# Early-fusion layer: weight preparation moved from the first turns to the last, own step lists for the first and last turns, maxima over two units

## The diff under test

1. The transfers of the last MLP's weights are issued when the last element has left FRONT (`h0_done` at B), into the room that FRONT used. Their scaling, rounding, transposing and keeping become named steps of the last two turns; the transposes use banks 6 and 7.
2. Turns -1 to 2 and 15 to 18 no longer use the common order: each engine has a list for the first four (HEAD) and one for the last (TAIL), with `step.element` tokens. The loop is as before. Among others, the W1 and W2 products of element 14 stand between the score products of element 15, and the `busy` calls there are gone, but for 25 matmuls at the end; `busy(40)` behind the first maximum is `busy(24)`.
3. The constants come in two groups, the first products wait for three of them only; exp of the mixing weights and the turn of Wgk1 are steps of the head. The transfers of the second element's input come earlier.
4. The maximum of the hidden values is taken in pieces of two units behind every second unit, in place of five and six.
5. In the output stage VectorE adds the 77-token part, which GpSimd did.

```diff
-MX_AT = (5, 5)
+NM = (NU + 1) // 2
+HEAD_PE = (
+    "gk1_turn kv0.0 kv1.0 q.0 den.0 xt.0 num.0 h0.0 kv0.1 kv1.1 q.1 den.1 num.1 ut.0 xt.1 lo.0 z01.0 h0.1 v01.0 v2.0 q0.0 "
+    "kv0.2 k0.0 q1.0 k1.0 g0.0 ktr.0 g1.0 U.0 sc0.0 q.2 va0.0 sc1.0 kv1.2 va1.0 sc2.0 ut.1 va2.0 den.2 ms0.0 lo.1 num.2 "
...
+TAIL_PE = (
+    "U.14 sc0.14 va0.14 sc1.14 va1.14 sc2.14 ut.15 va2.14 lo.15 ms0.14 z01.15 ms1.14 v01.15 v2.15 q0.15 wo2.14 wo01.14 "
+    "q1.15 k0.15 k1.15 g0.15 g1.15 ktr.15 u2t.14 U.15 sc0.15 w10.14 va0.15 sc1.15 w11.14 va1.15 sc2.15 w12.14 va2.15 ms0.15 "
+    "w13.14 ms1.15 gate_turn w14.14 w15.14 wo01.15 wo2.15 w2a.14 w2b.14 u2t.15 w2c.14 w10.15 w11.15 w12.15 w13.15 w14.15 "
+    "w15.15 down_turn w2a.15 w2b.15 w2c.15 up_turn busy25 ").split()
...
+TAIL_DVE = (
+    "S.14 zn.13 at0.14 sta1.15 at1.14 u.15 at2.14 scales_gu scales_d ex.14 scales_inv ow0.14 ow1.14 og.14 scan.15 dec.15 "
+    "x1.14 qt0.15 qt1.15 sta2.14 kt0.15 kt1.15 u2.14 zmx.13 S.15 at0.15 up_over at1.15 gate_over egc.15 at2.15 down_over "
+    "ow0.15 gate_round lk0.14 down_round ex.15 ow1.15 og.15 rest_round gate_keep lk1.14 lk2.14 x1.15 sta2.15 u2.15 add.14 "
+    "lk0.15 lk1.15 sta3.14 lk2.15 up_round down_keep zn.14 zmx.14 add.15 sta3.15 up_keep zn.15 zmx.15 ").split()
...
-            for k in range(-1, LOOPED[0]):
-                turn(0, k)
+            listed(head)
             with eng.Fori(0, (LOOPED[1] - LOOPED[0]) // 2) as i:
                 turn(i, LOOPED[0])
                 turn(i, LOOPED[0] + 1)
-            for k in range(LOOPED[1], B + 3):
-                turn(0, k)
+            listed(tail)
...
-            ffn(raw_g[:, 0:FC, :], A["w_gate"][0:FC * P, :].rearrange("(a p) b -> p a b", p=P))
...
+            sp.wait_ge(h0_done, B)
+            ffn(raw_g[:, 0:FC, :], A["w_gate"][0:FC * P, :].rearrange("(a p) b -> p a b", p=P))
...
-            pe.wait_ge(const_ready, 16 * N_CONST)
-            pe.wait_ge(prep_act, 3)
-            pe.wait_ge(prep_pool, 2)
...
+            pe.wait_ge(first_ready, 16 * N_FIRST)
+            pe.wait_ge(prep_dve, 1)
...
-            layers(pe, steps, ORDER_PE, {(B, "va0"): busy(8), (B, "sc2"): busy(3), (B, "va2"): busy(3), (B, "ms1"): busy(3),
-                                         (B, "wo2"): busy(14), (B, "u2t"): busy(24), (B, "w10"): busy(5), (-1, "h0"): late_in, (0, "ut"): weights_in, (0, "g1"): turn_up(qb, 6), (0, "end"): turn_rest})
...
+            alone["busy25"] = busy_0(25)
+            layers(pe, steps, ORDER_PE, HEAD_PE, TAIL_PE, alone)
...
             across(1)
-            busy(40)()
+            busy(24)()
...
-            layers(dve, steps, ORDER_DVE, {
-                (-1, "sta0"): late_in, (-1, "end"): row_scales, (0, "sta1"): over_rows((0,)), (0, "scan"): over_rows((1, 2)),
-                (0, "qt0"): round_weights, (0, "egc"): keep_up(wgT, 0), (0, "end"): keep_rest})
+            layers(dve, steps, ORDER_DVE, HEAD_DVE, TAIL_DVE, {
+                "ew_mask": ew_mask, "at0.0": late_in, "scales_gu": scales_gu, "scales_d": scales_d, "scales_inv": scales_inv,
+                "gate_over": rows_over(0, raw_g), "up_over": rows_over(1, raw_u), "down_over": rows_over(2, raw_d),
+                "gate_round": gate_round, "down_round": down_round, "rest_round": rest_round, "up_round": up_round,
+                "gate_keep": up_keep(wgT, 2), "down_keep": down_keep, "up_keep": up_keep(wuT, 4)})
...
-                    if u == MX_AT[0]:
-                        largest(i, 0, 0, MX_AT[1])
-                largest(i, 1, MX_AT[1], NU)
+                    if u and u % 2 == 0:
+                        largest(i, u // 2 - 1, u - 2, u)
+                largest(i, NM - 1, NU - 1, NU)
...
                 bank = PS[4 * par + 2 * b:4 * par + 2 * b + 2]
+                tt(otmp[b][0:TXT, 2, :], bank[1][0:TXT, 0:D], sdrow[0:TXT, :], ALU.mult).then_inc(oe_ready, 1)
                 tt(otmp[b][:, 0:2, :], bank[0][:].rearrange("p (a b) -> p a b", a=2),
-                   sdrow[:].unsqueeze(1).to_broadcast([P, 2, D]), ALU.mult)
-                tt(otmp[b][0:TXT, 2, :], bank[1][0:TXT, 0:D], sdrow[0:TXT, :], ALU.mult).then_inc(ot_ready, 1)
+                   sdrow[:].unsqueeze(1).to_broadcast([P, 2, D]), ALU.mult).then_inc(ot_ready, 1)
+                dve.wait_ge(oe_ready, j + 1)
+                dve.wait_ge(out_done[b], i * 32 + 32)
+                tt(outbuf[b][0:TXT, 2, :], otmp[b][0:TXT, 2, :], h2[0:TXT, j, 2, :], ALU.add).then_inc(oh_ready, 1)
...
-                    pool.wait_ge(ot_ready, j + 5)
+                    pool.wait_ge(oh_ready, j + 1)
                     pool.wait_ge(out_done[b], i * 32 + 32)
-                    g.tensor_tensor(outbuf[b][:, 0:2, :], otmp[b][:, 0:2, :], h2[:, j, 0:2, :], ALU.add)
-                    g.tensor_tensor(outbuf[b][0:TXT, 2, :], otmp[b][0:TXT, 2, :], h2[0:TXT, j, 2, :],
+                    g.tensor_tensor(outbuf[b][:, 0:2, :], otmp[b][:, 0:2, :], h2[:, j, 0:2, :],
                                     ALU.add).then_inc(of_ready, 1)
```

More of the change, by code:

```diff
@@ L63 @@
     "r3>> r1> xb> r2> xh> r0> hg> ").split()
+HEAD_PE = (
[5 rows of a table added]
+    "w2c.1 g0.2 ktr.2 g1.2 ").split()
+TAIL_PE = (
[3 rows of a table added]
+    "w15.15 down_turn w2a.15 w2b.15 w2c.15 up_turn busy25 ").split()
+HEAD_ACT = (
[3 rows of a table added]
+    "sq0.1 sq1.1 xo.3 lm0.1 lm1.1 X.1 xn.2 zl.2 zab0.2 zab1.2 zex.2 ").split()
+TAIL_ACT = (
[3 rows of a table added]
+    "hs2.14 xn2.15 hl0.15 hl1.15 hl2.15 hs0.15 hl3.15 hs1.15 hl4.15 hl5.15 hs2.15 ").split()
+HEAD_DVE = (
[4 rows of a table added]
+    "qt0.2 lk0.1 lk1.1 qt1.2 nm0.3 zmx.0 lk2.1 kt0.2 kt1.2 add.1 sta3.1 egc.2 ").split()
+TAIL_DVE = (
[3 rows of a table added]
+    "lk0.15 lk1.15 sta3.14 lk2.15 up_round down_keep zn.14 zmx.14 add.15 sta3.15 up_keep zn.15 zmx.15 ").split()
+HEAD_POOL = (
+    "r0.0 hg.0 r1.0 r0.1 hg.1 r1.1 xb.0 r2.0 r0.2 xb.1 xh.0 hg.2 ").split()
+TAIL_POOL = (
+    "r3.12 r1.14 r2.13 xh.13 r0.15 hg.15 r3.13 r1.15 xb.14 xb.15 r2.14 xh.14 r2.15 xh.15 r3.14 r3.15 ").split()
 def fusion_layer(nc, A, out):
@@ L157, in fusion_layer @@
         y = work([P, 2, L])
+        front_end = used[0]
         mixer = Slot()
@@ L355, in fusion_layer @@
         of_ready = sem("of_ready")
+        oe_ready = sem("oe_ready")
+        oh_ready = sem("oh_ready")
         amax_ready = sem("amax_ready")
@@ L364, in fusion_layer, with layers, listed @@
         MX, MY = PS[6], PS[7]
-        def layers(eng, steps, order, extra=None):
-            extra = extra or {}
+        def layers(eng, steps, order, head, tail, alone):
+            def listed(tokens):
+                for token in tokens:
+                    if token in alone:
+                        alone[token]()
+                    name, _, at = token.partition(".")
+                    if not at:
+                        continue
+                    j = int(at)
+                    steps[name](slots[j % 2], BANKS[j % 2], j, j // 2, j % 2)
             def turn(i, k):
-                for token in order + ["end"]:
+                for token in order:
                     name = token.rstrip(">")
[L372 to L375, removed]
                     n = k - STAGE[name] - token.count(">")
-                    if isinstance(i, int) and not 0 <= i * 2 + n < B:
-                        continue
                     steps[name](slots[n % 2], BANKS[n % 2], i * 2 + n, i + n // 2, n % 2)
-            for k in range(-1, LOOPED[0]):
-                turn(0, k)
+            listed(head)
             with eng.Fori(0, (LOOPED[1] - LOOPED[0]) // 2) as i:
@@ L409, in fusion_layer @@
         raw_k1 = raw(at + 3 * L, D, rows=16)
-        at = slots[1].raw_at
         n_gu = (FC + 1) * D
[L412 to L417, removed]
+        raw_g, raw_u = raw(0, n_gu, FC + 1), raw(n_gu, n_gu, FC + 1)
+        raw_d = raw(2 * n_gu, 2 * FF, 2)
+        at = 2 * n_gu + 2 * FF
+        qb = wdT[:]
+        qd = wuT[:]
+        qu = raw(at, n_gu // 2).bitcast(BF16).rearrange("p (a b) -> p a b", a=FC + 1)
+        dg = raw(at + n_gu // 2, 2 * P, 2)
+        assert at + n_gu // 2 + 2 * P <= front_end
         @block.sync
@@ L426, in late, with first @@
                 sp.dma_start(dst, src, allow_slow_non_contiguous=slow).then_inc(late_ready, 16)
[L428 to L439, removed]
+            def first(dst, src):
+                sp.dma_start(dst, src).then_inc(first_ready, 16)
             def weight_(dst, n):
@@ L444, in ffn @@
                 sp.dma_start(dst, src).then_inc(ffn_ready, 16)
-            late(causal[:], A["causal"])
-            for c in range(8):
-                late(Wgk2[16 * c:16 * c + 16, :], A["Wgk2"][:, (c // 4) * P:(c // 4 + 1) * P])
+            sp.dma_start(xs[0][0:C, :], A["x"][0:C, :]).then_inc(x_ready[0], 16)
+            first(w_kv, A["w_kv"])
+            sp.dma_start(x2s[0], A["x2"][0:P, :].rearrange("p (m l) -> p m l", m=KC)).then_inc(x_ready[0], 16)
+            first(w_q, A["w_q"])
+            first(bq[:, 0:1], A["bq"])
```

(160 more changed lines are left out.)

39 lines of the change are left out of this document (19 added, 20 removed), and 13 rows, old and new, of tables (HEAD_ACT, HEAD_DVE, HEAD_PE, TAIL_ACT).

## What the kernel has to compute

```python
h = tok(x)                                   # ew = exp(w_bias * mask); num / den mix; layernorm
h = concatenate([h, txt], axis=1)            # (16, 333, 256)
h = h + attn(layernorm(h))                   # gated scan, rmsnorm, Wo, then W1 (256x768), leaky relu squared, W2
h = h + ffn(layernorm(h))

def ffn(x):                                  # QMAX = 127
    xq = act_fake_quant(x, clip_x)           # one scale: max |x| over ALL elements
    gate = xq @ weight_fake_quant(w_gate).T  # 704 x 256, one scale per row of the weight
    up = xq @ weight_fake_quant(w_up).T
    hq = act_fake_quant(silu(gate) * up, clip_down)   # again one max over all elements
    return hq @ weight_fake_quant(w_down).T
```

## Where the time went without the edit

| | |
|---|---|
| median of 3 runs | 998.67 us (993.41 to 998.89) |
| profiled execution | 999.68 us, span 997.9 us |
| busy share of the span | TensorE 89%, VectorE 65%, ScalarE 47%, GpSimd 27% |
| first 12.5 us: TensorE busy, granted clock | 2.27 us, 1.00 |
| 12.5 to 37.5 us: TensorE busy, DMA rate | 12.09 us, 228 and 301 GB/s |
| 150 to 650 us (loop): TensorE busy | 489.82 us |
| 725 to 825 us: TensorE busy | 84.93 us, useless matmuls among them |
| 850 to 900 us (gate and up): TensorE, VectorE, ScalarE busy | 34.58, 41.81, 40.05 us |

### One profiled run, no edit

How to read it: one execution, slowest core, us unless ns; L and a number is a source line. 1 busy time by engine, 2 the same in 40 slices (tenths; PEclk the granted TensorE clock), 3 DMA queues, 4 the chain that set the end, 5 groups by cost and what they waited for, 6 DMA issues and landing times. The chain is left out here.

```text
span 997.9 us, 15382 instructions
## 1 busy us (share of the span) xinstructions
PE 891.6 (89%) x5246; PEld 628.1 (63%) x5246; DVE 651.5 (65%) x1626; ACT 471.8 (47%) x880; POOL 272.6 (27%) x239
## 2 busy tenths in 40 slices
PE   4479999999999999999999999999979977666886
PEld 3357777676777777777767677777756443333353
DVE  3656576767676665767676767666555434888595
ACT  1132544454454535354445445453535136887691
POOL 2211222212213222122221221221211103664087
PEclk9788999999999999999999999999979999999897
DMA  6500000000000000000000000000000000000023
GB/s 163 170 0 2 25 1 25 1 25 25 1 24 0 24 0 24 0 24 0 24 3 21 24 0 24 0 24 0 3 1 1 1 1 0 1 0 1 1 96 122
DMA packets 18972, 22.05 MB, mean 22 GB/s; under 512 B 3853, under 2 KB 15358, under 8 KB 18942
## 3 DMA queue, kind: packets, MB, share of 16 engines
q1 hardware_dynamic: 18942, 21.66, 7.6%
HBM read 16.20 MB, written 5.46 MB: 22 GB/s over the span
## 5 line engine op out<-in xcount | busy, mean ns | idle before, releaser
L1409 POOL TENSOR_TENSOR arena<-arena,poolc 128x3 f32<-128x3 f32 (+1 forms) x48 | 50.6, 1054 | 455.3 <-DVE arena L1118 455.3
L742 PE MATMUL bank<-wts,arena 128*128 128x256 f32 (+1 forms) x576 | 127.0, 380 | 0.7 <-ACT arena L965 0.7
L623 PE MATMUL bank<-arena,wts 128*128 128x333 f32 x384 | 123.6, 453 | 4.3 <-DVE arena L1184 4.3
L742 PEld LDWEIGHTS bank<-wts,arena 128*128 128x128 f32 (+1 forms) x576 | 101.4, 176 | 25.2 <-issue 1.2
L731 PE MATMUL bank<-arena,wts 128*128 128x333 f32 x384 | 112.0, 447 | 1.3 <-ACT arena L958 0.2
L731 PEld LDWEIGHTS bank<-arena,wts 128*128 128x128 f32 x384 | 71.5, 190 | 41.7 <-ACT arena L958 9.7
L650 PE MATMUL bank<-wts,arena 128*128 128x256 f32 x384 | 90.4, 385 | 1.9 <-ACT arena L897 1.1
L623 PEld LDWEIGHTS bank<-arena,wts 128*128 128x128 f32 x384 | 71.5, 193 | 31.3 <-DVE arena L1184 4.9
L650 PEld LDWEIGHTS bank<-wts,arena 128*128 128x128 f32 x384 | 71.5, 190 | 20.8 <-issue 8.6
L1267 DVE TENSOR_TENSOR h<-bank,arena 128x256 f32 (+3 forms) x48 | 17.3, 416 | 89.7 <-PE bank L742 89.7
L965 ACT ACTIVATE arena<-bank,b1c 128x333 f32<-128x333 f32 x96 | 49.7, 534 | 39.1 <-PE bank L731 39.1
(11 more groups left out here) (182 smaller groups left out, 1756.7 us busy)
## 6 DMA issues: line engine op xcount, KB each, us to landing
arena<-in_x SPq DMA_DIRECT2D x32, 256.0 KB, 3.5
out<-wts SPq DMA_DIRECT2D x16, 256.0 KB
wts<-in_W SPq DMA_DIRECT2D x2, 768.0 KB, 8.6
arena<-in_txt SPq DMA_DIRECT2D x16, 77.0 KB
out<-wts SPq DMA_DIRECT2D x16, 77.0 KB
arena<-in_w_down SPq DMA_DIRECT2D x1, 704.0 KB, 8.1
arena<-in_w_gate SPq DMA_DIRECT2D x1, 640.0 KB, 5.9
arena<-in_w_up SPq DMA_DIRECT2D x1, 640.0 KB, 4.9
```

Of the source, the lines that this page charges most:

```text
L623: last = mm(bk[b][:, 0:T], W[:, k, m * P:(m + 1) * P], w.xn[:, k, 0:T], start=(k == 0), stop=(k == KC - 1))
L742: last = mm(bk[2 - t][0:n, 0:D], w.hid[:, k, t0:t0 + n], W2[:, k, :], start=(k == 0), stop=(k == MC - 1), skip_group_check=True)
L1409: g.tensor_tensor(w.rs[:, 0, 0:n], w.pw[:, 0, 0:n], poolc[:, 0:n], ALU.pow).then_inc(sem_r, 1)
```

## Forecast, written ahead of the run

The prediction took TensorE to bind in the loop, unchanged at 46.4 us a turn, with gains only before and behind it: 18 + 9 + 3 + 5 + 4 = 39 us, so 960 us, range 942 to 979.

## Measured

New time over old: 0.9529, so faster.

The kernel after takes 949.28 us (median of 4 runs, 947.91 to 950.79), the kernel before 996.34 us beside it (993.41 to 998.89). The ratio is 0.9529, with a 95% interval of 0.949 to 0.9568. The profiled execution took 948.16 us, span 946.4 us. All runs told here are fast ones but one: in the session of the experiments the kernel before took 997.53 to 999.86 us in six runs (median 998.7) and 1019.6 us in a seventh, a slow one at a lower granted clock, which the ratios leave out.

What follows compares the result with a forecast made beforehand.

Steps and rivals of the forecast that it cites:

- the sum said 39: Whole kernel: gains of 18 (head), 9 (tail), 3 (useless matmuls), 5 (gate and up) and 4 us (output) add to 39.
- up to U of element 14 (18 forecast): Head: U of element 0 near 58 us instead of 75.82, and so the loop 18 us earlier.
- from there to the first maximum (9): Tail: net 9 us gained, from about 13 us less waiting, with the weights' preparation now on VectorE's queue there.
- The wait for the weights' transfers and VectorE's work in element 0's chain: Head: TensorE's 9.35 us wait before element 1's q product goes, and some 5 us of VectorE scaling and rounding.
- An earlier first product and the lists of the first turns: Head: an earlier first product gives about 4 us more.
- Element 15's projections ahead of element 14's W1 and W2: Tail: element 15's FIRST no longer waits for element 14's W1 and W2 products, about 13 us less.
- The preparation in its new place: Tail: about 15 us of weight preparation on VectorE's queue, partly in its idle time; the tail's net gain is 9 us.
- The useless matmuls behind the first maximum: Behind the first maximum: 40 useless matmuls of 11.52 us become 24, quantizing the first pair then bounds; 3 us gained.
- Maxima in shorter pieces: Gate and up stage: shorter pieces stall the products less, and the last one is shorter; 5 us gained over the stage.
- Output stage: Output: GpSimd loses half its instructions, VectorE gains a small one per element and a transfer wait; 4 us gained.

## Afterwards

### Why the time fell by 47 us, and the sum said 39

Two things made most of it, and each was undone or done alone. The main one is that the last MLP's weight preparation is gone from the first turns: the kernel before with only that left out took 975.22 us against 998.7, and U of element 14 (U is an element's last step before its attention scores; the hardware loop ends about there) started 23.3 us earlier, at 702.46 us instead of 725.77. The other is the order of the last turns, which runs element 15's projections ahead of element 14's W1 and W2 products: the new kernel with the old order there took 969.38 us against 949.28, and 17.0 of these 20 us lie in the stretches that the order touches. From the kernel before to the kernel after these stretches, U of element 14 to the first maximum, fell by less, from 93.91 to 81.45 us; the new kernel with the old order takes 98.45 us there, with the preparation among its steps.

The prediction had both mechanisms and gave both too little: 960 us was forecast, 949.28 measured. By traces the span fell by 51.5 us, from 997.9 to 946.4: 25.6 up to U of element 14 (18 forecast), 12.5 from there to the first maximum (9), 6.3 to the first gate product (3), 2.4 to the second maximum (5) and 4.7 behind it (4). The medians differ by 47.1, as the profiled execution of the kernel before was one of its longer ones (999.68 us).

**The wait for the weights' transfers and VectorE's work in element 0's chain: 9.35 + 5 us were forecast, 23.3 us measured.** This term failed by its size. Between the kernel before and the same kernel without the preparation, element 1's q product starts 9.4 us earlier (39.86 and 30.50 us): the wait was right. Another 9.9 us are gained from there to U of element 0 (75.82 and 56.52 us), where 5 were forecast, and 4.1 us between U of element 0 and U of element 1 (50.26 and 46.20 us), where nothing was forecast. From there to U of element 14 both kernels take the same time within 0.1 us. VectorE's timeline of the kernel before shows the part that was seen, the wait for the last transfer and the two big reductions behind it, and the parts that stand later in the chain:

```profile
34.02 3.41 DVE L1056 TENSOR_REDUCE gsc<-arena 128x6 f32<-128x1536 f32 x2 [5.89 <-DMA arena<-in_w_down]
37.39 0.06 DVE L1057 MEMSET gsc<- 128x6 f32 x1
37.48 1.62 DVE L1059 TENSOR_REDUCE gsc<-arena 128x2 f32<-128x1408 f32 x1
...
59.28 2.62 DVE L1078 TENSOR_SCALAR arena<-arena 128x1536 bf16<-128x1536 f32 x3
```

What was left out shows on TensorE. Its timeline of the kernel before has the transposes of the weights in front of U of element 0, which starts at 75.82 us:

```profile
62.84 4.81 PE L623 MATMUL bank<-arena,wts 128*128 128x333 f32 x8 [4.32 <-DVE arena L1184]
67.44 0.73 PE L659 MATMUL bank<-ident,arena 128*128 128x128 f32 x4
68.00 1.09 PE L521 MATMUL bank<-identb,arena 128*128 128x128 bf16 x12
69.03 1.39 PE L623 MATMUL bank<-arena,wts 128*128 128x333 f32 x4
70.25 1.09 PE L521 MATMUL bank<-identb,arena 128*128 128x128 bf16 x12
72.79 0.91 PE L532 MATMUL bank<-identb,arena 128*128 128x128 bf16 x11 [1.45 <-DVE wuT L1088]
```

From 70.25 us to the next element's product at 74.23 us TensorE does nothing but this work of the preparation and a wait of 1.45 us for VectorE's copies; and the eight products behind the 4.32 us wait take 4.81 us, where the same eight take 2.51 us in the kernel before without the preparation. The windows say why (busy us of PE, PEld, DVE, ACT and POOL, granted clock, DMA share, GB/s). They give, for the kernel before:

```profile
25.00:37.50 12.50, 2.84 (x20) 2.28 (x18) 4.78 (x11) 1.68 (x4) 2.91 (x3) 0.71 1.00 301
37.50:50.00 12.50, 8.96 (x40) 6.53 (x41) 10.93 (x26) 2.88 (x6) 3.27 (x4) 0.75 0.15 36
50.00:62.50 12.50, 8.51 (x36) 5.86 (x34) 8.98 (x25) 5.68 (x12) 0.00 (x0) 0.93 0.00 1
62.50:75.00 12.50, 10.72 (x63) 7.56 (x64) 5.66 (x19) 3.25 (x7) 2.89 (x3) 0.77 0.01 1
75.00:87.50 12.50, 12.50 (x88) 9.66 (x87) 6.33 (x27) 2.89 (x6) 0.91 (x1) 0.61 0.00 1
...
12.50:75.00 62.50, 40.29 (x194) 29.86 (x194) 35.92 (x83) 15.84 (x33) 9.07 (x10) 0.83 0.40 113
```

and for the same kernel without the preparation:

```profile
25.00:37.50 12.50, 7.83 (x47) 6.27 (x46) 7.41 (x26) 3.66 (x8) 6.01 (x7) 1.00 0.49 147
...
75.00:87.50 12.50, 12.43 (x53) 8.54 (x52) 8.52 (x23) 7.30 (x15) 3.17 (x2) 1.00 0.21 47
...
12.50:75.00 62.50, 51.12 (x304) 38.28 (x304) 34.90 (x85) 22.72 (x47) 12.43 (x14) 1.00 0.27 77
```

The granted clock (the last but two number) over 12.5 to 75 us is 0.83 in the first and 1.00 in the second. In the kernel before TensorE is busy for 2.84 of 12.5 us in 25 to 37.5 us, and the clock stays below 1.00 in every window from there to 87.5 us, so for a part of each at the lower level of 1.2 GHz; even in 75 to 87.5 us, where TensorE is busy throughout, it got 0.61. The 4.1 us in the turn from U of element 0 begin there, with hardly any of the preparation left in it. So the waits in front of TensorE cost their own length here and then slower matmuls behind them; the sum counted the length alone. No run took out the transfers, VectorE's work or the transposes one by one, so the 9.9 us are not divided among them. The Trainium skill, "TensorE: Matmul & The Clock Gate", section "What's actually happening", says that the array is throttled by default and that activity releases it; the windows above agree in so far as the kernel with fewer waits has the higher clock, 1.00 against 0.83.

**An earlier first product and the lists of the first turns: 4 us were forecast.** Between the two kernels that have no preparation in the first turns, the old one with it left out and the new one, U of element 14 differs by 2.3 us (702.46 and 700.16). With the common order put back into the first four turns of the new kernel it starts at 701.03 us, so 1.4 us are the constants and transfers and 0.9 the lists. In the time the lists bring nothing: with the common order the new kernel took 948.49 us, with them 949.28. They bring U of element 0 from 55.09 to 50.60 us. The lists reorder TensorE's work ahead of the loop and take none away; from 75 to 87.5 us TensorE is busy for 12.4 to 12.5 us in all of these kernels.

**Element 15's projections ahead of element 14's W1 and W2: 13 us were forecast, 13.84 measured** (U to U, 46.24 to 32.40 us). Reading this as TensorE's fixed order of steps, in which the second to last element's products held the last one up, was right: with the old order back, U to U took 46.90 us. The W1 and W2 products then took the places of useless matmuls between element 15's score steps; from U of element 15 to the maximum the time grew by only 1.38 us.

**The preparation in its new place: 4 us of cost were forecast, 0.3 measured.** Left out of the new kernel, it changes neither the time (949.78 us without it, 949.28 with it) nor, by more than 0.26 us, the way from U of element 14 to the maximum. The new order has a part in that: with the old order in the last turns this way took 98.45 us with the preparation and 93.91 in the kernel before, which has none there. VectorE's timeline of the new kernel shows where it went:

```profile
710.71 3.40 DVE L1131 TENSOR_REDUCE gsc<-arena 128x6 f32<-128x1536 f32 x2
...
714.16 1.62 DVE L1136 TENSOR_REDUCE gsc<-arena 128x2 f32<-128x1408 f32 x1
718.87 0.85 DVE L1308 SCALAR_TENSOR_TENSOR arena<-arena 128x666 f32<-128x666 f32 x1 [3.09 <-ACT arena L1021]
...
734.89 1.66 DVE L1147 TENSOR_SCALAR arena<-arena,ginv 128x256 f32<-128x256 f32 x6
737.06 0.42 DVE L1298 TENSOR_TENSOR arena<-bank,causal 128x256 f32<-128x256 f32 x1 [0.51 <-PE bank L749]
```

Behind the two reductions VectorE still waits 3.09 us for ScalarE, and behind the scaling of a weight 0.51 us for the scores of TensorE: these steps end before the chain needs the engine. The transfers cost nothing: they are issued from 681 us on, ahead of the reductions by 30 us. So the same 17 us of VectorE work (the sum of its rows), with its transfers and transposes, cost 23.3 us in the first turns, where it stands in the chain of element 0, and 0.3 in the last, where it stands in waits.

**The useless matmuls behind the first maximum: 3 us were forecast, 6.31 measured** (from the maximum to the first gate product, 13.62 to 7.31 us). The forecast counted 16 fewer of them; the rest also ran at a higher clock. The 40 of before took 11.52 us, 0.288 each, behind a wait of 6.21 us for VectorE, with a granted clock of 0.75 from 812 to 825 us; the 24 of after took 5.34 us, 0.223 each, behind 25 other useless matmuls that fill that wait, at 1.00 from 775 to 788 us. In the kernel before, the first two elements were quantized at 825.74 us, and their transposes came only behind the 40, at 831.30. In the kernel after the quantizing bounds, as the forecast had it: the second element's transposes wait for it. From the timeline of TensorE's weight loads:

```profile
787.52 0.34 PEld L851 LDWEIGHTS bank<-identb,wts 128*128 128x128 bf16 x6 [0.30 <-DVE wts L1408]
```

That the 25 matmuls keep the clock up was read from these two traces; leaving them out was not tried.

**Maxima in shorter pieces: 5 us were forecast, 2.4 measured** (96.09 to 93.67 us; 93.60 to 93.71 in the three other kernels with short pieces). Here the mechanism failed for all pairs but the last. A pair takes as long as before: the piece behind the sixth unit starts at 840.08, 851.92 and 863.67 us in the old kernel, 11.84 and 11.75 us apart, and the first two-unit piece of a pair at 805.48 and 817.23 us in the new one, 11.75 us apart. So the long pieces did not set the pace; what sets it is not shown. The gain lies at the end: from the first gate product to the transposes for the last pair it takes 79.49 us before and 79.56 after, from there to the second maximum 16.60 and 14.11. Of these 2.5 us, 1.1 are the shorter last piece, with 1.46 us from VectorE's last product to the second maximum, where it was 2.53. The other 1.4 are what the forecast meant for every pair: in the last one TensorE's products waited 1.43 and 1.52 us for VectorE in the old kernel, and at most 0.39 us in the new one. That this term was off by only 2.6 us is in part luck.

**Output stage: 4 us were forecast, 1.8 to 4.7 measured.** With the old stage it took 68.51 and 68.55 us in two kernels, with the new one 63.81, 65.38, 66.68 and 66.50 us in four. The direction is the same in all four and the size is not; the step was not undone alone, so its share is argued. VectorE is now the full engine there, 24.58 of 25 us.

### What to carry to other kernels

Work that only the end of a program needs should not stand in its first turns: while a pipeline fills, one element's chain runs through all the engines and such work stands in it. The last turns have waits that can take it, if the order of steps puts it there: the same preparation cost some 23 us in the first turns and 0.3 in the last. In the last turns of a pipeline, let the last element's steps go first and the one before it fill the waits. Lists for the first turns that only reorder the binding engine's work moved the first element here by 4.5 us and the loop by 0.9.

### What the runs showed of the hardware

VectorE and GpSimd lengthened each other's instructions in the output stage. VectorE's timeline has the clip of a pair's 3663 bf16 values per partition at 1.20 us with GpSimd idle and at 2.08 us beside it, and GpSimd's add of 128x512 takes 1.28 us with VectorE idle (at 896.91 us) and 2.07 beside VectorE's work on these values; from the kernel after, VectorE and GpSimd together:

```profile
905.65 2.07 POOL L1544 TENSOR_TENSOR wts<-wts,h 128x512 f32<-128x512 f32 x1 [0.45 <-DVE wts L1459]
...
906.70 2.09 DVE L1446 TENSOR_SCALAR wts<-wts 128x3663 bf16<-128x3663 bf16 x1
```

GpSimd's add ends at 907.72 us, and the clip at 908.79, 1.07 us later: nearly all of the clip's usual length lies behind the add. The Trainium skill, "SBUF — State Buffer", section "SBUF: two separate sides", says that these two engines share a port pair under an exclusive lock, which some of VectorE's instructions need (those in a two-port mode or with two inputs in SBUF), and that the later one then blocks; these rows agree with it, 2.09 us against 1.20.
